# Attention scores of two query tiles as paired 64-row matmuls, with the order of TensorE and ScalarE changed around them

**Profile.** The page is one execution under the profiler, slowest core; times in us unless marked ns, Lnnn a source line. Parts: engine busy times, 40 slices in busy tenths (PEclk is TensorE's granted clock), DMA queues, the critical chain, the costliest instruction groups (busy, mean ns, idle before and its releaser), DMA issues.

```text
span 4379.0 us, 81526 instructions
## 1 busy us (share of the span) xinstructions
PE 4322.7 (99%) x27264; PEld 3818.0 (87%) x27264; DVE 3138.6 (72%) x4544; ACT 2902.3 (66%) x5393; POOL 1658.9 (38%) x1226
## 2 busy tenths in 40 slices
PE   7999999999999999999999999999999999999999
PEld 6888888888888888888888888888888888888888
DVE  7777777677776767767777676777777767677666
ACT  5676666666666666666666666666666666666665
POOL 2343433334333333433344333443334333343331
PEclk9999999999999999999999999999999999999999
DMA  6213232332323223232232332323323232232223
GB/s 201 82 51 92 88 104 83 90 92 83 107 78 93 88 85 104 78 102 85 87 95 87 93 92 83 97 85 93 96 80 100 85 102 80 87 98 87 73 83 102
DMA packets 168207, 402.28 MB, mean 92 GB/s; under 512 B 21969, under 2 KB 31441, under 8 KB 167761
## 3 DMA queue, kind: packets, MB, share of 16 engines
q1 hardware_dynamic: 167760, 396.59, 29.8%
HBM read 253.37 MB, written 42.47 MB: 68 GB/s over the span
## 4 chain that ended last, share of the span: by engine, by line
PE 95%; DVE 3%; issue 1%; ACT 0%; DMA 0%; POOL 0%; DVEq 0%; SPq 0%; POOLq 0%
PE ps_f L503 30%; PE ps_o L587 22%; PE ps_s L570 21%; PE ps_t L557 20%; PE ps_o L547 1%; DVE pt_lo L808 1%; DVE nmax L802 0%; DVE gn_a L888 0%; DVE gn_c L890 0%; DVE gvar L886 0%; PE ps_s L653 0%; DVE gvar L884 0%; PE ps_s L503 0%; PE ps_o L594 0%; DMA R<-x 0%
## 5 line engine op out<-in xcount | busy, mean ns | idle before, releaser
L802 DVE TENSOR_REDUCE nmax<-ps_s 128x1 f32<-128x1024 f32 x1024 | 1253.1, 1224 | 1156.9 <-PE ps_s L570 1120.0
L691 ACT CAST pt_hi<-ps_t 128x512 fp32r<-128x512 f32 x2048 | 1103.6, 590 | 1307.1 <-PE ps_t L557 1305.9
L808 DVE TENSOR_TENSOR pt_lo<-ps_t,pt_hi 128x512 fp32r<-128x512 f32 x2048 | 1310.0, 681 | 8.3 <-ACT pt_hi L691 4.6
L682 ACT ACTIVATE prob<-ps_s,nmax 128x1024 f32<-128x1024 f32 x1024 | 1152.4, 1125 | 90.6 <-DVE nmax L802 60.6
L570 PE MATMUL ps_s<-K,Q 128*128 128x512 f32 x4096 | 1140.1, 400 | 7.2 <-issue 5.3
L557 PEld LDWEIGHTS ps_t<-ident,prob 128*128 128x128 f32 x8192 | 952.7, 140 | 169.4 <-DVE pt_lo L808 37.2
L557 PE MATMUL ps_t<-ident,prob 128*128 128x128 f32 x8192 | 1068.6, 273 | 16.6 <-DVE pt_lo L808 15.1
L587 PE MATMUL ps_o<-pt_hi,V 128*128 128x256 f32 x4096 | 1044.3, 293 | 3.2 <-DVE U L822 2.1
L503 PE MATMUL ps_f<-h_hi,w_ring 128*128 128x512 f32 x3024 | 1034.1, 403 | 0.8 <-issue 0.8
L587 PE MATMUL ps_o<-pt_lo,V 128*128 128x256 f32 x4096 | 1002.0, 283 | 0.0
L570 PEld LDWEIGHTS ps_s<-K,Q 128*128 128x128 f32 x4096 | 730.8, 189 | 137.1 <-issue 10.7
(11 more groups left out here) (96 smaller groups left out, 2853.4 us busy)
## 6 DMA issues: line engine op xcount, KB each, us to landing
w_ring<-w_scr SPq DMA_DIRECT2D x251, 512.0 KB, 3.6
K<-K SPq DMA_DIRECT2D x256, 256.0 KB, 3.7
x_t<-x SPq DMA_DIRECT2D x64, 512.0 KB, 4.5
Q<-kq SPq DMA_DIRECT2D x256, 128.0 KB, 2.3
R<-r_scr SPq DMA_DIRECT2D x128, 256.0 KB, 3.8
res<-x SPq DMA_DIRECT2D x120, 256.0 KB, 3.3
out<-res SPq DMA_DIRECT2D x120, 256.0 KB, 2.0
U<-x SPq DMA_DIRECT2D x16, 512.0 KB, 5.3
```

Source lines behind the costliest of these rows:

```text
L682: nc.scalar.activation(prob[:, i % 2, :], ps_s[:, i % 2, :], ACT.Exp, bias=nmax[:, i % 2:i % 2 + 1], accum_out=rsum[:, par, i:i + 1]).then ...
L691: nc.scalar.copy(pt_half(pt_hi, i, half), ps_t_half(half)).then_inc(pt_hi_done, 1)
L802: nc.vector.tensor_reduce(nmax[:, i % 2:i % 2 + 1], ps_s[:, i % 2, :], AX, ALU.max, negate=True).then_inc(max_done, 1)
L808: nc.vector.tensor_tensor(pt_half(pt_lo, i, half), ps_t_half(half), as32(pt_half(pt_hi, i, half)), ALU.subtract).then_inc(pt_lo_done, 1)
```

**Old kernel.**

- time, median of 3 runs (lowest to highest): 4381.75 us (4378.32 to 4383.03)
- span of the profiled execution: 4379.0 us
- TensorE matmul busy: 4322.7 us (99%)
- TensorE weight load busy: 3818.0 us (87%)
- VectorE busy: 3138.6 us (72%)
- ScalarE busy: 2902.3 us (66%)
- GpSimd busy: 1658.9 us (38%)
- chain that ended last: PE: 95%
- of it: projections (L503), P times V (L587), scores (L570), transposes (L557): 30%, 22%, 21%, 20%

**Computes.**

```python
N, C, H, W = 16, 512, 32, 32            # S = H * W = 1024, 8 heads of D = 64
h = _group_norm(x, norm_w, norm_b)      # 32 groups
qkv = einsum('nchw,oc->nohw', h, qkv_w) + qkv_b
q, k, v = split(qkv, 3, axis=1)         # each (N, 8, 64, S)
attn = softmax(einsum('nhds,nhdt->nhst', q, k) * D ** -0.5)
out = einsum('nhst,nhdt->nhds', attn, v)
out = einsum('nchw,oc->nohw', out, proj_w) + proj_b
return out + x
```

**Modification.** The scores of two tiles (u = 0, 1) are computed in one go: three products (hi hi, hi lo, lo hi) of 64 rows each, tile 0 from partitions 0 to 63 and tile 1 from 64 to 127, alternating, into their own buffers of `ps_s`. The product lo lo is no longer formed. `Q` is laid out by part and by tile for that; GpSimd splits it in smaller pieces, and four copies instead of two move half of it across partitions. TensorE transposes the even tile, then computes the scores of the next two tiles when both exponentials are done. ScalarE takes both exponentials in the odd step, with the odd tile's evacuation between them.

```diff
@@ -130,7 +130,8 @@
         h_hi = sb("h_hi", [P128, KT, S], f32r)
         h_lo = sb("h_lo", [P128, KT, S], f32r)
         w_ring = sb("w_ring", [P128, WRING, 2, KT, P128], f32r)
-        Q = sb("Q", [P128, 2, 2, S], f32r)
+        Q = sb("Q", [P128, 2, 2, 2, ST // 2, P128], f32r)
+        q_hi = sb("q_hi", [P128, ST // 4, P128], f32r)
         K = sb("K", [P128, 2, 2, 2, S], f32r)
         V = sb("V", [P128, 2, ST, 2, 2 * D], f32r)
         pt_hi = sb("pt_hi", [P128, 2, ST, GW], f32r)
...
@@ -282,6 +283,10 @@
 
             return (x_t[:, 0, :], x_t[:, 1, :], U[:, PAIRS - 1, :], R[:])[k]
 
+        def q_tiles(half):
+
+            return kq32[:, half, :].rearrange("p (g u s) -> p g u s", u=2, s=P128)
+
         def stat_tile(use):
 
             return (use + 2) % KT
...
@@ -342,9 +347,11 @@
             def move_q(P, par, half):
 
                 sp.wait_ge(split_done, P * 4 + 3 + half)
-                cols = slice(half * HALF, (half + 1) * HALF)
-                sp.dma_start(Q[D:P128, par, 0, cols].bitcast(fp32), kq32[0:D, half, :]).then_inc(q_moved[half], 16)
-                sp.dma_start(Q[0:D, par, 1, cols].bitcast(fp32), kq32[D:P128, half, :]).then_inc(q_moved[half], 16)
+                groups = slice(half * ST // 4, (half + 1) * ST // 4)
+                lo = q_tiles(half)
+                for hd, src, dst in ((0, slice(0, D), slice(D, P128)), (1, slice(D, P128), slice(0, D))):
+                    sp.dma_start(Q[dst, par, hd, 0, groups, :].bitcast(fp32), q_hi[src].bitcast(fp32)).then_inc(q_moved[half], 16)
+                    sp.dma_start(Q[dst, par, hd, 1, groups, :].bitcast(fp32), lo[src, :, 1 - hd, :]).then_inc(q_moved[half], 16)
 
             def spread_r(P, par):
 
...
@@ -557,21 +564,21 @@
                         last = nc.tensor.transpose(ps_t[:, cols], prob[:, i % 2, cols], ident[:])
                     last.then_inc(ptrans_done, 1)
 
-            def scores(P, par, i):
-
-                if i == 0:
+            def scores_two(P, par, g):
+
+                if g == 0:
                     pe.wait_ge(k_copied, (P + 1) * 64)
-                    pe.wait_ge(q_moved[0], (P + 1) * 32)
-                if i == ST // 2:
-                    pe.wait_ge(q_moved[1], (P + 1) * 32)
-                hd, t = i // ST, i % ST
+                    pe.wait_ge(q_moved[0], (P + 1) * 64)
+                if g == ST // 4:
+                    pe.wait_ge(q_moved[1], (P + 1) * 64)
+                hd, g = g // (ST // 2), g % (ST // 2)
                 for half in range(2):
-                    for hl in range(2):
-                        last = nc.tensor.matmul(ps_s[:, i % 2, half * HALF:(half + 1) * HALF],
-                                                Q[:, par, hd, t * P128:(t + 1) * P128],
-                                                K[:, par, hd, hl, half * HALF:(half + 1) * HALF],
-                                                start=(hl == 0), stop=(hl == 1))
-                last.then_inc(scores_done, 1)
+                    for j, (ql, kl) in enumerate(((0, 0), (0, 1), (1, 0))):
+                        for u in range(2):
+                            last = nc.tensor.matmul(ps_s[:, u, half * HALF:(half + 1) * HALF], Q[u * D:(u + 1) * D, par, hd, ql, g, :],
+                                                    K[u * D:(u + 1) * D, par, hd, kl, half * HALF:(half + 1) * HALF],
+                                                    start=(j == 0), stop=(j == 2))
+                last.then_inc(scores_done, 2)
 
             def pv_group(P, par, g):
                 pe.wait_ge(pt_lo_done, 2 * (P * TILES + 2 * g + 2))
...
@@ -620,11 +626,13 @@
                     p, i = q // TILES, q % TILES
                     P = n * PAIRS + p
                     pe.wait_ge(exp_done, P * TILES + i + 1)
-                    if i + 2 < TILES:
-                        scores(P, p % 2, i + 2)
-                    elif p < PAIRS - 1 or has_next:
-                        scores(P + 1, (p + 1) % 2, i + 2 - TILES)
                     transpose_p(P, i)
+                    if i % 2 == 0:
+                        pe.wait_ge(exp_done, P * TILES + i + 2)
+                        if i + 2 < TILES:
+                            scores_two(P, p % 2, i // 2 + 1)
+                        elif p < PAIRS - 1 or has_next:
+                            scores_two(P + 1, (p + 1) % 2, 0)
                     if i == 0 and (p > 0 or has_prev):
                         pv_group(P - 1, (p - 1) % 2, GRP - 1)
                         transpose_r(P - 1)
...
@@ -751,16 +759,19 @@
             exp_tile(0, 0, 0)
             v_hi(0, 0, 2)
             v_hi(0, 0, 3)
+            exp_tile(0, 0, 1)
 
             def body(n, has_prev, has_next):
                 for q in range(PAIRS * TILES):
                     p, i = q // TILES, q % TILES
                     P = n * PAIRS + p
-                    if i + 1 < TILES:
-                        exp_tile(P, p % 2, i + 1)
-                    elif p < PAIRS - 1 or has_next:
-                        exp_tile(P + 1, (p + 1) % 2, i + 1 - TILES)
+                    more = i % 2 == 1 and (i + 1 < TILES or p < PAIRS - 1 or has_next)
+                    nP, npar, ni = (P, p % 2, i + 1) if i + 1 < TILES else (P + 1, (p + 1) % 2, 0)
+                    if more:
+                        exp_tile(nP, npar, ni)
                     pt_hi_tile(P, i)
+                    if more:
+                        exp_tile(nP, npar, ni + 1)
 
                     if (j := vt_at(q - 1, has_next)) is not None:
                         act.wait_ge(vtrans_done, (n * PAIRS + j[0]) * PIECES + j[1] + 1)
...
@@ -1030,16 +1041,38 @@
                 cols = slice(half * HALF, (half + 1) * HALF)
                 pool.wait_ge(qkv32_done, P * CHUNKS + c + 1 if computed is None else computed)
                 rows = (slice(0, D), slice(D, P128))
-                hi = [Q[rows[hd], par, hd, cols] if t == 2 else K[rows[hd], par, hd, 0, cols] for hd in range(2)]
                 count = P * 4 + (c if c < 2 else c - 2) + 1
+                if t == 2:
+                    if half == 1:
+                        pool.wait_ge(q_moved[0], (P + 1) * 64)
+                    elif not (isinstance(P, int) and P == 0):
+                        pool.wait_ge(q_moved[1], P * 64)
+                    groups = slice(half * ST // 4, (half + 1) * ST // 4)
+                    full = q_tiles(half)
+                    ones = one[:].rearrange("p (a b) -> p a b", a=1).broadcast_to((P128, ST // 4, P128))
+                    for hd in range(2):
+                        stays = Q[rows[hd], par, hd, 0, groups, :]
+                        nc.gpsimd.tensor_tensor(stays, full[rows[hd], :, hd, :], ones[rows[hd]], ALU.mult)
+                        ins = nc.gpsimd.tensor_tensor(q_hi[rows[hd]], full[rows[hd], :, 1 - hd, :], ones[rows[hd]], ALU.mult)
+                    ins.then_inc(kq_hi_done, 1)
+                    pool.wait_ge(kq_hi_done, count)
+                    for hd in range(2):
+                        stays = Q[rows[hd], par, hd, 0, groups, :].bitcast(fp32)
+                        nc.gpsimd.tensor_tensor(Q[rows[hd], par, hd, 1, groups, :], full[rows[hd], :, hd, :], stays, ALU.subtract)
+                        moves = full[rows[hd], :, 1 - hd, :]
+                        ins = nc.gpsimd.tensor_tensor(moves, moves, q_hi[rows[hd]].bitcast(fp32), ALU.subtract)
+                    ins.then_inc(split_done, 1)
+                    pool.wait_ge(split_done, count)
+                    return
+                hi = [K[rows[hd], par, hd, 0, cols] for hd in range(2)]
                 for hd in range(2):
                     ins = nc.gpsimd.tensor_tensor(hi[hd], kq32[rows[hd], half, :], one[rows[hd], :].broadcast_to((D, HALF)),
                                                   ALU.mult)
                 ins.then_inc(kq_hi_done, 1)
                 pool.wait_ge(kq_hi_done, count)
                 for hd in range(2):
-                    lo = kq32[rows[hd], half, :] if t == 2 else K[rows[hd], par, hd, 1, cols]
-                    ins = nc.gpsimd.tensor_tensor(lo, kq32[rows[hd], half, :], hi[hd].bitcast(fp32), ALU.subtract)
+                    ins = nc.gpsimd.tensor_tensor(K[rows[hd], par, hd, 1, cols], kq32[rows[hd], half, :],
+                                                  hi[hd].bitcast(fp32), ALU.subtract)
                 ins.then_inc(split_done, 1)
                 pool.wait_ge(split_done, count)
 
```

More of the change, by code:

```diff
@@ L467, in _ @@
             sp.wait_ge(v_lo_done, PAIRS * N_IMG * PIECES)
-            sp.wait_ge(q_moved[0], PAIRS * N_IMG * 32)
-            sp.wait_ge(q_moved[1], PAIRS * N_IMG * 32)
+            sp.wait_ge(q_moved[0], PAIRS * N_IMG * 64)
+            sp.wait_ge(q_moved[1], PAIRS * N_IMG * 64)
             for m in range(KT):
@@ L606, in _ @@
             transpose_v(0, 0)
-            scores(0, 0, 0)
+            scores_two(0, 0, 0)
             pe.wait_ge(v_lo_done, 1)
             transpose_v(0, 1)
-            scores(0, 0, 1)
             for piece in (2, 3):
```

(2 more changed lines are left out.)

**Estimate beforehand.** The prediction took the TensorE sequence, busy 99% of the span, as the bound. It summed 4382 - 233 (scores) + 108 (shape changes) + 64 (VectorE's wait) + 10 (slots without filler) = 4331 us, predicting 4330, range 4230 to 4430.

**Effect.** Change in run time: +3.3%.

The changed kernel takes 4524.26 us (4523.27 to 4527.54) against 4382.39 us before: ratio 1.0328, 95% interval 1.0314 to 1.0343. It is 142 us slower; 51 us less was forecast, and the range ended at 4430.

A forecast was written before the change was run, and what follows sets the result against it.

The forecast's parts named there:

- slots without filler work: TensorE's slots with no filler work between were given a possible added 10 us in all.
- Pairs side by side: Twelve 64-row score matmuls run as six steps, 1.37 us against 1.82: 0.455 us saved per group, 233 us; 8 in 10.
- The rival, one after the other: The two row halves' score matmuls run serially, twelve steps of 0.228 us, 2.73 us: about 4848 us; slower given 0.35.
- The price of changing shape: Two matmul shape changes per group at 0.08 us each, plus 0.05 for the second half's later start: 0.21 us, 108 us.
- VectorE's wait: Odd tile's second four transposes wait 0.25 us for VectorE's maximum and subtractions in half of the groups: 64 us added.

**Why the prediction was wrong.**

The change makes the scores of two query tiles as twelve 64-row matmuls in two halves of the array, puts the even tile's transposes ahead of them, and was forecast to save 51 us. It cost 142 us: the kernel takes 4524 us where it took 4382. **The main causes are two waits of TensorE that the change brings, worth 150 us together: for VectorE (91 us, where the forecast had 64) and for its own code behind the loop's branch (58.5 us, for which it had no term). What the matmuls save is nearly used up by the change of the array's shape (195 us, where it had 108).** The edits that isolate them add up: moving the loop in TensorE's program gave back 58.5 us (4465.8), letting VectorE subtract before the maximum 91 us more (4374.7), and what is left is 7.6 us faster than before. 58.5 + 91.1 - 7.6 = 142.0.

The traces show the same inside the loop over images. One turn, the mean of the 13 between TensorE's recorded branches, and what the profiled execution takes outside these turns, in us:

| kernel | one turn | outside |
|---|---|---|
| before | 270.95 | 856.6 |
| changed | 279.97 | 881.8 |
| changed, loop moved | 275.02 | 887.0 |
| and VectorE subtracts first | 269.14 | 874.1 |
| the same with 128-row scores | 271.12 | 879.0 |

Of the 142 us, 117 lie in the 13 turns: moving the loop takes 64 of them back (the idle transposes that move it cost about 5 us at the start, so the time shows 58.5), VectorE's order 76, and the kernel is then 24 us faster there than before. The new order itself, with 128-row scores and without the two waits, costs next to nothing in a turn. Outside the turns the change lost 25 us, most of it in the first and the last image; the forecast had 10 us for slots without filler work, and this part was not taken apart.

**Pairs side by side: right.** The prediction gave 8 in 10 to the two row halves running together. The two matmuls of a pair mostly start 3 or 4 ns apart, and pairs follow each other at 0.231 us, as single 128-row matmuls did at 0.228. The rival, one after the other and 4848 us, did not come.

**The price of changing shape: mis-sized, 0.21 us per group against 0.38.** It was taken from a step between two kinds of 128-row work. Run in the same order with 128-row scores, the kernel shows the real one, in medians of the distances between first starts:

| per group of two tiles, us | 64 rows | 128 rows |
|---|---|---|
| even transposes to scores | 0.967 | 0.790 |
| scores to probabilities times V | 1.589 | 1.911 |
| probabilities times V, sixteen | 2.003 | 1.913 |
| sum | 4.559 | 4.614 |

Going in costs 0.967 - 0.790 = 0.18 us. The scores take 1.589 where six steps of 0.231 are 1.386, 0.20 more; the 128-row form takes 1.911 where eight of 0.2275 are 1.820, 0.09 more, so 0.11 is due to the shape. The work behind takes 2.003 - 1.913 = 0.09 longer. That is 0.38 us, of the 1.820 - 1.386 = 0.43 that the steps save as measured (the sum had 0.455), and 512 x 0.38 = 195 us where 108 stood in the sum. The net, 0.055 us per group or 28 us, agrees with the two kernels without VectorE's wait: 4405.1 us with 128-row scores, 4374.7 us with 64-row ones. The Trainium skill, page "TensorEngine Tiling (Array Packing)", section Tiling Modes, says that changing the tiling mode drains the engine. The 0.18 us on the way in agree with that; the drain itself is not seen in a trace, and the page gives no price.

**VectorE's wait: right in kind, 64 us against 91.** The forecast was that VectorE, which reduces the maximum of the new scores before it subtracts the even tile, holds up the odd transposes by 0.25 us in the half of the groups that have no V transposes between. (It let the second four transposes start at 2.79 us and TensorE be there at 2.54; its own terms add up to 0.20 + 1.23 + 1.29 = 2.72 and 2.00 + 0.1 + 0.4 = 2.50, 0.22 apart.) In the kernel with the loop moved, the odd transposes take a median of 1.011 us there, 0.22 more than the 0.790 before. But groups with V transposes lose too (0.839 on average), and some wait shows outside that block, ahead of it. Putting the subtraction first removed it: 0.935 to 0.794 us on average, 512 x 0.14 = 72 us of the 91. About 10 more lie ahead of the odd transposes (0.184 to 0.122 us from the last probability-value matmul in 166 groups without V transposes), and about 10 in the stop at the loop's branch, told below. The wait depends on when the scores end: with the slower 128-row scores the same order loses 177 us to it (4582.3 against 4405.1).

**Code loading: not in the sum at all, 58.5 us.** Once per image TensorE's program branches back. The changed kernel then runs five transposes and stops for 1.9 to 3.0 us, 34 us in 13 loops, between two transposes that wait for no data. Behind it the granted clock is 0.50, 1.2 GHz of 2.4, for 6.8 us, which makes up most of the other 30 of the 64 us in these loops. Thirty-two idle transposes at the program's start, which move the loop by 64 instructions and touch nothing in it, removed both. Conversely, 35 of them gave the unchanged kernel the stop, and it went from 4382.2 to 4417.6 us, 29 of these 35 us in the loop. The place follows from counting TensorE's recorded instructions. The changed kernel has 3764 ahead of its loop and stops after 13 more, at 3777; the kernel before with 35 idle transposes has 3506 ahead and stops after 15, at 3521. The two places lie 256 apart, as ends of equal blocks of code would. Without the idle transposes the old loop has 3437 ahead, so the end at 3521 lies 84 instructions into it. There no stop shows: the work of the 84, with all sixteen probability-value matmuls, lasts long enough to cover the fetch of the next block, as it seems; in the new loop the work of 13 doesn't. The code packets fit: 18 in a turn of the changed loop and 17 with the loop moved. In both, the second starts some 5 us after the branch, but with the loop moved TensorE doesn't stop for it. The Trainium skill, page "Runtime: NRT & Kernel Launch", section Instruction fetch mechanics, says that code comes in 16 KiB blocks of 256 instructions and that a taken branch to a place outside the loaded blocks forces a fetch. The traces agree, with stops 256 instructions apart and packets of 16,384 bytes. The page says that branching costs a stall; that the stall depends on where in a block the target lies is this case's.

At the branch itself TensorE stops for 1.4 to 1.6 us where it stopped for 0.2 to 0.6, about 1 us more in each of 13 loops. The traces show where that comes from. The branch is recorded for 3.5 to 4.3 us in each of these kernels, and TensorE meanwhile does what was issued ahead of it: 16 matmuls, 3.5 us, before the change; 11 matmuls, 2.9 us, after it; 16 again with VectorE subtracting first, where the stop is 0.6 to 0.9 us. So the program came late to the branch, and VectorE's order was the reason for most of it.

**What to carry to other kernels.**

Price a change of array shape in the kernel at hand, in and out, before counting what row halves save: here 0.38 of 0.43 us went to it. More matmuls per change should carry it better, which no run here tried. When the order of one engine changes, read the neighbour's queue again: VectorE's unchanged order was fine for scores ahead of the transposes and cost 91 us behind them. And when code in or ahead of a loop changes length, look at what stands behind the branch: a shift of 64 instructions was worth 58 us.

**What the runs showed of the hardware that was not expected.**

- A stop for code, with the engine's data all there, shows in the profile as a wait for "issue" in the middle of a block of equal instructions, 1.6 to 3.0 us each here; the runs that moved the loop took it away and brought it about, with one packet of code less or more in each turn.
- After stops of 1.4 to 1.6 and 1.9 to 3.0 us with five transposes between them, the granted clock was 0.50 for 6.8 us, 13 times of 13; after the stop of about 1.5 us alone, in the kernel with the loop moved, it stayed at 1.00. After stops of 0.4 to 0.6 and 1.6 to 2.2 us, in the kernel before with 35 idle transposes, it was 0.50 for 3.4 us in 4 turns of 13.
- What a taken branch costs TensorE depends on how much work stands issued ahead of it: of 3.5 to 4.3 us, 0.2 to 1.05 were left as a stop behind 16 matmuls, 1.4 to 1.7 behind 11.
- Two 64-row matmuls in the two row halves kept the step of one 128-row matmul, 0.231 us against 0.228, with twelve weight loads in six steps.
